# State space stage of a decoder: output projection and next norm moved into the next batch's loop, input weights in pieces, gate products in halves

## Chip, core and metric

One core of a Trainium2 chip. The metric is the device time of one launch in microseconds (us). The program has six stages, A to F; the change touches stage D alone, the state space layer (`mamba`).

## What is computed

For each of four batches of 512 rows and 512 columns, stage D computes this (cut from the reference; the rows are layer-normed first and the result is added to them):

```python
proj = jnp.einsum('blh,eh->bel', x, Win)              # Win: 2048 x 512
hs, gate = (proj[:, :DI], proj[:, DI:])               # DI = 1024
hs = _silu(conv4(hs) + bconv)                         # 4 taps along the row axis
ssm_p = jnp.einsum('bdl,pd->blp', hs, Wx)             # 128 + 16 + 16
dt_in, Bm, Cm = ssm_p[..., :R], ssm_p[..., R:R + N], ssm_p[..., R + N:]
dt = softplus(jnp.einsum('blr,dr->bld', dt_in, Wdt) + bdt)
h = exp(A * dt_t) * h + dt_t * B_t * hs_t             # 16 states a channel, 512 steps
y = sum_n(h * C_t) + hs * D
out = jnp.einsum('bdl,hd->blh', y * _silu(gate), Wout)
```

## The kernel before

Channels lie on the 128 partitions, in 8 blocks (d = 0 to 7), and the 512 rows of a batch on the free axis. A batch goes through these parts, in this order:

- **Norm and turn.** VectorE takes the row statistics (line 113), ScalarE the square root (136), VectorE normalises (124), TensorE turns the rows to columns (151) and ScalarE moves them to `xT` (142).
- **Input projection.** TensorE makes the eight blocks of `hs` (1296, 64 passes, since a float32 product is two passes), VectorE the four taps (1389, 1392), ScalarE the SiLU (1245). Then come the small products with `Wx` (1306), the spreading of B and C over all partitions through DRAM (1173, 1177), the products with `Wdt` (1312) and the softplus (1253 to 1262, 1401).
- **The loop of units.** 64 units, eight a block; a unit is two of the 16 states. I call the eight units of one block a step. ScalarE makes exp(A dt) in PSUM (1270), GpSimd the products dt hs B for two units at a time in a ring of six slots (1210), VectorE scans (1367). The scan is weighted by C, for units 0, 2 and 4 of a step by GpSimd (1219), for the others by VectorE (1373). TensorE adds the weighted units of a step with 32 passes of an identity (1330), and VectorE's `finish` adds hs D (1377). GpSimd's product for a pair of units waits until TensorE has summed the unit that had the slot six units ago (1208). Before unit 2 of each step TensorE makes the block of the gate in the other PSUM bank (1321, 8 passes); ScalarE copies it after its exponentials of unit 4 (1275).
- **The end of a batch.** Two SiLUs of the gate (1278), two products with y (1421), the output projection of 64 passes (1337) and four residual adds (1428), with the rows loaded and stored by SyncE (1184 to 1187). The norm of the next batch stands between the products and the adds in VectorE's order; TensorE turns the next rows after the output projection; the next input projection follows.

Each engine works through its own list, held together by semaphores. Batches 0 to 2 are one loop in the program, batch 3 is written out behind it. All weights are loaded once at the beginning of the stage (1166 to 1169) and stay.

In TensorE's order the end of a batch reads:

```python
                for i in range(TT):
                    for d in range(DC):
                        pe.wait_ge(yg_ready, 1 + 2 * b + d // 4 + 1)
                        last = pe.matmul(ps[:, 4 + i, :], gate[:, d, i * P:(i + 1) * P], w_out[:, d, :],
```

Of the kernel before, what the change touches and what calls it, by code (L numbers as in the profile page):

```python
# [1095 lines left out]
def mamba(nc, ps, ident, eps, x_in, x_out, dram):  # L1096


    with ExitStack() as ctx:
# [3 lines left out]
        ln = Columns(st, ps, ident, eps, xT, xn=ring[:, 4:6, :, :].rearrange("p s n t -> p (s n) t"))  # L1103
        w_in = st.sb("w_in", [P, HC, 2 * DI])
# [7 lines left out]
        gate = st.sb("gate", [P, DC, T])  # L1112
# [3 lines left out]
        u = st.sb("u", [P, 2, T])  # L1116
        dt_in, bc = u[:, 0, :], u[0:2 * NS, 1, :]
        soft = [ring[:, 2 * g:2 * g + 2, :, :].rearrange("p s n t -> p (s n) t") for g in range(2)]
        x = soft[0]
        col_in, x_in_s, x_out_s = st.sem("col_in"), st.sem("x_in"), st.sem("x_out")  # L1120
        w_in_in, w_x_in, w_out_in = st.sem("w_in_in"), st.sem("w_x_in"), st.sem("w_out_in")
# [24 lines left out]
        yg_ready = st.sem("yg_ready")  # L1146
# [14 lines left out]

        @block.sync
        def _(sp):
            sp.dma_start(ln.xn[:, :, :], rows_of(x_in, 0)).then_inc(rows_in, 16)
            sp.dma_start(col[:, :, :], dram["mb_cols"]).then_inc(col_in, 16)
            sp.dma_start(w_in[:, :, :], dram["WinT"].rearrange("(c p) e -> p c e", p=P)).then_inc(w_in_in, 16)
            sp.dma_start(w_x[:, :, :], dram["WxT"].rearrange("(c p) e -> p c e", p=P)).then_inc(w_x_in, 16)
            sp.dma_start(w_dt[:, :], dram["WdtT"]).then_inc(w_x_in, 16)
            sp.dma_start(w_out[:, :, :], dram["WoutT"].rearrange("(c p) e -> p c e", p=P)).then_inc(w_out_in, 16)
# [11 lines left out]
            with sp.Fori(0, B - 1) as b:  # L1181
                spread(b)
                sp.wait_ge(summed, 1 + NU * (b + 1))
                sp.dma_start(ln.xn[:, :, :], rows_of(x_in, b + 1)).then_inc(rows_in, 16)
                sp.dma_start(x[:, :, :], rows_of(x_in, b)).then_inc(x_in_s, 16)
                sp.wait_ge(added, 1 + TT * b + TT)
                sp.dma_start(rows_of(x_out, b), x[:, :, :]).then_inc(x_out_s, 16)
            spread(B - 1)
            sp.wait_ge(summed, 1 + NU * B)
            sp.dma_start(x[:, :, :], rows_of(x_in, B - 1)).then_inc(x_in_s, 16)  # L1190
# [3 lines left out]

        @block.gpsimd
        def _(pool):
            with pool.Fori(0, B) as b:

                def times_hs(d):
                    pool.wait_ge(dt_ready, 1 + 2 * b + 2)  # L1200
# [1465 lines left out]
```

## Time and profile before

| | |
|---|---|
| median of 3 runs | 5311.63 us (5309.43 to 5312.28) |
| the profiled execution | 5303.98 us, its span 5302.2 us |
| stage D in the span | about 1030 to 2393 us |
| granted TensorE clock, mean | 0.916 |
| busy in the span: PE, DVE, ACT, POOL | 81%, 55%, 35%, 29% |

PE is TensorE, PEld its loading of weights, DVE VectorE, ACT ScalarE, POOL GpSimd, SPq the queue of SyncE. A row of the timeline gives the start, the duration, the engine, the line, the operation and how many instructions are merged in it; in square brackets stands how long the engine had been idle and what ended that. Busy shares are over all six stages, so for one stage the rows of its own stretches are needed. The granted clock is told in shares of full speed.

### The profile page before, as it was taken

The numbers are of one execution on the slowest core, as the hardware profiler recorded it, in microseconds if no ns is written. First come the engines' busy times: TensorE is split into PE (matmuls) and PEld (weight loads), VectorE is DVE, ScalarE is ACT, GpSimd is POOL, SyncE is SP. The second block draws the span as 40 slices with busy tenths as digits, with TensorE's granted clock in tenths as the row PEclk, the third lists the DMA queues.
The fourth block names the chain that finished last, engine by engine and source line by source line (L and its number), as shares of the span: only waits on it lengthen the run. The fifth ranks groups of instructions, "written<-read, shape, count | busy, mean of one in ns | idle before, by whom it ended". The sixth has DMA issues, their size and how long they took to land. (4 is left out here: it accounts for less than half of the span.)

```text
span 5302.2 us, 52057 instructions
## 1 busy us (share of the span) xinstructions
PE 4299.9 (81%) x13839; PEld 2179.1 (41%) x13854; DVE 2891.8 (55%) x4193; ACT 1872.7 (35%) x3146; POOL 1548.2 (29%) x1188
## 2 busy tenths in 40 slices
PE   7997434467777677677999999999995589999996
PEld 3443212222323223233554554554553355555553
DVE  7873388569487594875544554653653732222222
ACT  3432256344333333333543542552541012222221
POOL 0100000059195491960000000000000366666653
PEclk9998767789889899898999999999998699999998
DMA  2113401210200102003000000000003058888866
GB/s 96 55 48 129 153 8 40 89 64 0 88 0 24 64 0 88 0 10 125 8 33 17 9 32 17 9 14 35 1 1 143 0 135 198 201 203 203 195 131 159
DMA packets 169146, 374.26 MB, mean 71 GB/s; under 512 B 12560, under 2 KB 48016, under 8 KB 161680
## 3 DMA queue, kind: packets, MB, share of 16 engines
q1 hardware_dynamic: 125968, 271.54, 15.0%
q0 software_dynamic: 43008, 100.69, 9.8%
q8 instruction: 78, 1.28, 0.1%
q14 instruction: 92, 0.75, 0.0%
HBM read 274.66 MB, written 97.52 MB: 70 GB/s over the span
## 5 line engine op out<-in xcount | busy, mean ns | idle before, releaser
L1330 PE MATMUL ps<-mb_ring,ident 128*128 128x512 f32 x1024 | 546.8, 683 | 317.0 <-POOL mb_ring L1219 273.4
L1984 POOL TENSOR_SCALAR rt_at_row<-rt_count,rt_slot_row 128x128 f32<-128x128 f32 x128 | 83.1, 667 | 1851.0 <-DVE rt_entry L2252 1849.9
L1210 POOL TENSOR_TENSOR mb_ring<-mb_u,mb_bcs 128x2048 f32<-128x2048 f32 x128 | 577.8, 4517 | 31.3 <-PE ps L1330 30.5
L2507 PE MATMUL ps<-sp_w_gu,sp_xgT 128*128 x1536 | 529.7, 488 | 2.7 <-ACT sp_xgT L2458 2.5
L1330 PEld LDWEIGHTS ps<-mb_ring,ident 128*128 128x128 f32 x1024 | 210.3, 215 | 651.0 <-POOL mb_ring L1219 300.2
L1270 ACT ACTIVATE ps<-mb_dt,mb_neg_a 128x511 f32<-128x511 f32 x512 | 329.5, 681 | 324.4 <-DVE ps L1367 233.8
L1580 ACT ACTIVATE ca_prob<-ps,ca_ntop,ca_q_scale 128x640 f32<-128x640 f32 (+3 forms) x256 | 267.6, 1045 | 417.4 <-DVE ca_ntop L1790 335.8
L1703 PE MATMUL ps<-ca_pT,ca_v 128*128 128x512 f32 (+3 forms) x1024 | 410.9, 526 | 0.6 <-ACT ca_pT L1591 0.5
L1367 DVE TENSOR_TENSOR_SCAN ps<-ps,mb_ring 128x1024 f32<-128x1024 f32 x160 | 367.4, 2296 | 60.4 <-ACT ps L1270 54.9
L2525 PE MATMUL ps<-sp_w_d,sp_hidT 96*128 x768 | 361.2, 593 | 0.0
L2436 POOL DMA_INDIRECT out_rows<-sp_y,sp_out_idx x192 | 308.2, 1605 | 175.3 <-POOL sp_out_idx L2430 160.4
L2507 PEld LDWEIGHTS ps<-sp_w_gu,sp_xgT 128*128 128x128 f32 x1536 | 277.9, 191 | 157.8 <-issue 6.1
L2557 DVE TENSOR_TENSOR sp_hid<-ps,sp_act_g 128x192 f32<-128x192 f32 x192 | 68.7, 358 | 496.1 <-ACT sp_act_g L2467 496.1
L1786 DVE TENSOR_REDUCE ca_top<-ps 128x1 f32<-128x640 f32 (+3 forms) x256 | 261.3, 1021 | 78.2 <-PE ps L1683 78.0
L2549 DVE TENSOR_SCALAR sp_y<-ps,ex_slot_share 128x512 f32<-128x512 f32 x192 | 144.1, 751 | 263.8 <-PE ps L2525 235.5
L2458 ACT ACTIVATE sp_xgT<-ps 128x512 f32<-128x512 f32 x192 | 114.7, 597 | 472.3 <-PE ps L2496 472.1
L1678 PE MATMUL ps<-ca_kT,ca_qT 128*128 128x512 f32 x512 | 263.5, 596 | 3.9 <-ACT ca_kT L1572 3.9
L1661 PE MATMUL ps<-ca_wq,ca_xT 128*128 128x512 f32 x512 | 234.8, 603 | 13.6 <-issue 11.7
L1693 PE MATMUL ps<-ident,ca_prob 128*128 128x128 f32 x1664 | 225.9, 274 | 22.3 <-DVE ca_prob L1799 22.3
L1367 DVE TENSOR_TENSOR_SCAN mb_ring<-ps,mb_ring 128x1024 f32<-128x1024 f32 x96 | 218.6, 2277 | 45.6 <-POOL mb_ring L1210 45.6
L1693 PEld LDWEIGHTS ps<-ident,ca_prob 128*128 128x128 f32 x1664 | 195.2, 141 | 113.0 <-issue 83.4
L2425 POOL DMA_INDIRECT sp_xg<-xn_rows,sp_idx x192 | 193.6, 1009 | 155.1 <-POOL sp_idx L2421 145.3
(398 smaller groups left out, 7294.5 us busy)
## 6 DMA issues: line engine op xcount, KB each, us to landing
sp_w_gu<-in_guT SPq DMA_DIRECT2D x64, 768.0 KB, 6.8
mb_bcs<-bc_rows SPq DMA_DIRECT2D x32, 1024.0 KB, 11.7
sp_w_d<-in_downT SPq DMA_DIRECT2D x64, 384.0 KB, 8.9
ctx_kv<-tm_kv SPq DMA_DIRECT2D x32, 256.0 KB, 2.1
mb_ring<-residual SPq DMA_DIRECT2D x8, 1024.0 KB, 5.7
sp_parts<-out_rows SPq DMA_DIRECT2D x8, 1024.0 KB, 7.6
tm_x_rows<-in_x SPq DMA_DIRECT2D x4, 1024.0 KB, 5.2
tm_ctxT<-in_ctxT SPq DMA_DIRECT2D x4, 1024.0 KB, 5.5
```

The costliest lines, as they stand in the source:

```text
L1210: pool.tensor_tensor(ring[:, s:s + 2, :, :].rearrange("p s n t -> p (s n) t"), u[:, d % 2, :].rearrange("p (a t) -> p a t", a=1).to_broadc ...
L1270: last = act.activation(da(k)[:, i, 1:], dt[:, d, 1:], ACT.Exp, scale=neg_a[:, d, 2 * j + i:2 * j + i + 1])
L1330: last = pe.matmul(ps[:, d % 2, :], ident, slot(k)[:, i, :], start=(j == 0 and i == 0), stop=(j == PU - 1 and i == 1))
L1367: dve.tensor_tensor_scan(h, da(k).rearrange("p n t -> p (n t)"), db, 0.0, ALU.mult, ALU.add).then_inc(scanned, 1)
L1580: act.activation(prob[:, k % 2, 0:w], ps[:, 2 * (k % 2):2 * (k % 2) + 2, :].rearrange("p a n -> p (a n)")[:, 0:w], ACT.Exp, bias=ntop[:, k ...
L1678: pe.matmul(ps[:, 2 * (k % 2), :], q, kT[:, h // HG, 0:MEM], start=True, stop=True)
L1693: last = pe.transpose(ps[:, 4 + half, a * P:(a + 1) * P], prob[:, k % 2, m * P:(m + 1) * P], ident)
L1703: last = pe.matmul(ps[:, 6 + h % 2, s0:T], v[:, m, h // HG * DH:(h // HG + 1) * DH], pT[h % 2][:, m, s0:T], start=(m == 0), stop=(m == KT ...
L1786: own.inc(dve.tensor_reduce(top[:, k % 2:k % 2 + 1], ps[:, 2 * (k % 2):2 * (k % 2) + 2, :].rearrange("p a n -> p (a n)")[:, 0:w], AX.X, AL ...
L2436: pool.indirect_dma_start(out_rows[s % ACCS], bass.IndirectOffsetOnAxis(ap=out_idx[s][:, 0:1], axis=0), y[s][:, :], None, compute_op=ALU.a ...
L2507: last = pe.matmul(ps[:, 2 + s % 2, 0:2 * FI], xgT[:, s % 2, c, :], w_gu[:, w * HC + c, :], start=(c == 0), stop=(c == HC - 1))
L2525: last = pe.matmul(ps[:, 6 + s % 2, :], hidT[:, s % 2, a, :], w_d[:, w * 2 + a, :], start=(a == 0), stop=(a == 1))
```

## The change

The output projection of batch b, its residual adds, loads and stores go into steps 0 to 3 of batch b + 1, one 128-row tile a step, in two halves, ahead of the sums of units 5 and 6. They use the PSUM bank of the gate, which is free from the copy on. Only the last batch's output projection stays at the end. The statistics of the next batch's rows are taken at unit 4 of step 5, the square root by ScalarE at unit 2 of step 6, and the rows are normalised at unit 6 of step 6, in a buffer of their own. The input weights lie in six buffers of 256 KB (a piece is one block of 128 outputs) and are loaded again in every batch. The gate product of a step is made in two halves, before units 2 and 3, and copied after unit 5. There are twelve gate blocks in place of eight. GpSimd multiplies the first four with y, VectorE the other four. The loops over batches are written out.

The diff without its unchanged lines and without the declarations of semaphores:

```diff
@@ -1100,8 +1100,9 @@
-        ln = Columns(st, ps, ident, eps, xT, xn=ring[:, 4:6, :, :].rearrange("p s n t -> p (s n) t"))
-        w_in = st.sb("w_in", [P, HC, 2 * DI])
+        ln = Columns(st, ps, ident, eps, xT)
+        WP, GS = 6, 12
+        w_in = st.sb("w_in", [P, WP, HC, P])
@@ -1109,16 +1110,19 @@
-        gate = st.sb("gate", [P, DC, T])
+        gates = st.sb("gates", [P, GS, T])
+        x = st.sb("x", [P, 2, H])
-        x = soft[0]
...
+        x_end = soft[0]
@@ -1143,7 +1147,7 @@
...
@@ -1159,14 +1163,27 @@
+        def gate(b, d, n=1):
+            s = (DC * b + d) % GS
+            return gates[:, s:s + n, :]
+
+        def piece(b, e):
+            m = 2 * DC * b + e
+            return m % WP, 1 + 16 * (m // WP + 1)
+
-            sp.dma_start(ln.xn[:, :, :], rows_of(x_in, 0)).then_inc(rows_in, 16)
-            sp.dma_start(col[:, :, :], dram["mb_cols"]).then_inc(col_in, 16)
-            sp.dma_start(w_in[:, :, :], dram["WinT"].rearrange("(c p) e -> p c e", p=P)).then_inc(w_in_in, 16)
-            sp.dma_start(w_x[:, :, :], dram["WxT"].rearrange("(c p) e -> p c e", p=P)).then_inc(w_x_in, 16)
-            sp.dma_start(w_dt[:, :], dram["WdtT"]).then_inc(w_x_in, 16)
-            sp.dma_start(w_out[:, :, :], dram["WoutT"].rearrange("(c p) e -> p c e", p=P)).then_inc(w_out_in, 16)
+            w_pieces = dram["WinT"].rearrange("(c p) (k e) -> k p c e", p=P, e=P)
+
+            def load_piece(b, e):
+                if e >= DC + WP:
+                    sp.wait_ge(gate_psum, 1 + DC * b + e - DC - WP + 1)
+                elif e >= WP:
+                    sp.wait_ge(hs_psum, 1 + DC * b + e - WP + 1)
+                elif b:
+                    sp.wait_ge(gate_psum, 1 + DC * (b - 1) + DC + e - WP + 1)
+                s = piece(b, e)[0]
+                sp.dma_start(w_in[:, s, :, :], w_pieces[e]).then_inc(w_in_in[s], 16)
@@ -1178,24 +1195,54 @@
-            with sp.Fori(0, B - 1) as b:
+            def load_x(b, i):
+                sp.wait_ge(x_out_s[i % 2], 1 + 16 * (2 * b + i // 2))
+                sp.dma_start(x[:, i % 2, :], rows_of(x_in, b)[:, i, :]).then_inc(x_in_s[i % 2], 16)
+
+            def store_x(b, i):
+                sp.wait_ge(added, 1 + TT * b + i + 1)
+                sp.dma_start(rows_of(x_out, b)[:, i, :], x[:, i % 2, :]).then_inc(x_out_s[i % 2], 16)
+
+            sp.dma_start(ln.xn[:, :, :], rows_of(x_in, 0)).then_inc(rows_in, 16)
+            sp.dma_start(col[:, :, :], dram["mb_cols"]).then_inc(col_in, 16)
+            for e in range(WP):
+                load_piece(0, e)
+            sp.dma_start(w_x[:, :, :], dram["WxT"].rearrange("(c p) e -> p c e", p=P)).then_inc(w_x_in, 16)
+            sp.dma_start(w_dt[:, :], dram["WdtT"]).then_inc(w_x_in, 16)
+            sp.dma_start(w_out[:, :, :], dram["WoutT"].rearrange("(c p) e -> p c e", p=P)).then_inc(w_out_in, 16)
+            for b in range(B):
+                for e in range(WP, DC + WP):
+                    load_piece(b, e)
-                sp.wait_ge(summed, 1 + NU * (b + 1))
-                sp.dma_start(ln.xn[:, :, :], rows_of(x_in, b + 1)).then_inc(rows_in, 16)
-                sp.dma_start(x[:, :, :], rows_of(x_in, b)).then_inc(x_in_s, 16)
-                sp.wait_ge(added, 1 + TT * b + TT)
-                sp.dma_start(rows_of(x_out, b), x[:, :, :]).then_inc(x_out_s, 16)
-            spread(B - 1)
+                if b + 1 < B:
+                    sp.wait_ge(ln.turned, 1 + HC * (b + 1))
+                    sp.dma_start(ln.xn[:, :, :], rows_of(x_in, b + 1)).then_inc(rows_in, 16)
+                if b:
+                    load_x(b - 1, 0)
+                    load_x(b - 1, 1)
+                load_piece(b, DC + WP)
+                load_piece(b, DC + WP + 1)
+                for i in range(TT):
+                    if b:
+                        store_x(b - 1, i)
+                        if i < 2:
+                            load_x(b - 1, i + 2)
+                    if b + 1 < B:
+                        load_piece(b + 1, i)
+                if b + 1 < B:
+                    for e in range(TT, WP):
+                        load_piece(b + 1, e)
-            sp.dma_start(x[:, :, :], rows_of(x_in, B - 1)).then_inc(x_in_s, 16)
+            sp.dma_start(x_end, rows_of(x_in, B - 1)).then_inc(x_end_in, 16)
-            sp.dma_start(rows_of(x_out, B - 1), x[:, :, :]).then_inc(x_out_s, 16)
-            sp.wait_ge(x_out_s, 1 + 16 * B)
+            sp.dma_start(rows_of(x_out, B - 1), x_end).then_inc(x_end_out, 16)
+            for s in range(2):
+                sp.wait_ge(x_out_s[s], 1 + 32 * (B - 1))
+            sp.wait_ge(x_end_out, 17)
-            with pool.Fori(0, B) as b:
-
+            def batch(b):
@@ -1227,24 +1274,24 @@
+                pool.wait_ge(gate_ready, 1 + 2 * b + 1)
+                pool.wait_ge(y_read, 1 + DC * b + 4)
+                pool.tensor_tensor(gate(b, 0, 4), gate(b, 0, 4), hs[:, 0:4, :], ALU.mult).then_inc(yg_p, 1)
+
+            for b in range(B):
+                batch(b)
-
-            def columns(b):
-
-                ln.scalar_sd(act, b)
-                act.wait_ge(gate_psum, 1 + DC * b)
-                ln.scalar_move(act, b)
-
-            def batch(b):
+            ln.scalar_sd(act, 0)
+            ln.scalar_move(act, 0)
+            for b in range(B):
-                act.wait_ge(x_out_s, 1 + 16 * b)
@@ -1270,32 +1317,47 @@
-                    if j == 4:
+                    if j == 5:
-                        act.activation(gate[:, d, :], ps[:, (d + 1) % 2, :], ACT.Copy).then_inc(gate_moved, 1)
+                        act.activation(gate(b, d), ps[:, (d + 1) % 2, :], ACT.Copy).then_inc(gate_moved, 1)
+                    if d == 6 and j == 2 and b + 1 < B:
+                        ln.scalar_sd(act, b + 1)
-                    act.activation(gate[:, 4 * g:4 * g + 4, :], gate[:, 4 * g:4 * g + 4, :], ACT.Silu).then_inc(gate_ready, 1)
-
-            columns(0)
-            with act.Fori(0, B - 1) as b:
-                batch(b)
-                columns(b + 1)
-            batch(B - 1)
+                    act.activation(gate(b, 4 * g, 4), gate(b, 4 * g, 4), ACT.Silu).then_inc(gate_ready, 1)
+                if b + 1 < B:
+                    ln.scalar_move(act, b + 1)
-                pe.wait_ge(w_in_in, 17)
-                pe.wait_ge(added, 1 + TT * b)
+                    s, n = piece(b, c)
+                    pe.wait_ge(w_in_in[s], n)
-                        last = pe.matmul(ps[:, 2 + c % 6, :], w_in[:, h, c * P:(c + 1) * P], xT[:, h, :],
+                        last = pe.matmul(ps[:, 2 + c % 6, :], w_in[:, s, h, :], xT[:, h, :],
+
+            def gate_products(b, d, hh):
+                s, n = piece(b, DC + d)
+                if hh[0] == 0:
+                    pe.wait_ge(w_in_in[s], n)
+                for h in hh:
+                    last = pe.matmul(ps[:, (d + 1) % 2, :], w_in[:, s, h, :], xT[:, h, :],
+                                     start=(h == 0), stop=(h == HC - 1))
+                if hh[-1] == HC - 1:
+                    last.then_inc(gate_psum, 1)
+
+            def out_products(b, i, bank, dd):
+                for d in dd:
+                    last = pe.matmul(ps[:, bank, :], gate(b, d)[:, 0, i * P:(i + 1) * P], w_out[:, d, :],
+                                     start=(d == 0), stop=(d == DC - 1))
+                if dd[-1] == DC - 1:
+                    last.then_inc(o_ready, 1)
@@ -1311,16 +1373,24 @@
+                pe.wait_ge(w_out_in, 17)
-                    pe.wait_ge(y_read, 1 + DC * b + max(d - 1, 0))
+                    if b and 1 <= d <= TT:
+                        pe.wait_ge(added, 1 + TT * (b - 1) + d)
-                            for h in range(HC):
-                                last = pe.matmul(ps[:, (d + 1) % 2, :], w_in[:, h, DI + d * P:DI + (d + 1) * P],
-                                                 xT[:, h, :], start=(h == 0), stop=(h == HC - 1))
-                            last.then_inc(gate_psum, 1)
+                            gate_products(b, d, (0, 1))
+                        if j == 3:
+                            gate_products(b, d, (2, 3))
+                        if b and d < TT and j == 5:
+                            pe.wait_ge(gate_moved, 1 + DC * b + d + 1)
+                            pe.wait_ge(yg_p, 1 + b)
+                            pe.wait_ge(yg_v, 1 + b)
+                            out_products(b - 1, d, (d + 1) % 2, range(0, 4))
+                        if b and d < TT and j == 6:
+                            out_products(b - 1, d, (d + 1) % 2, range(4, 8))
@@ -1330,27 +1400,21 @@
-                pe.wait_ge(w_out_in, 17)
-                for i in range(TT):
-                    for d in range(DC):
-                        pe.wait_ge(yg_ready, 1 + 2 * b + d // 4 + 1)
-                        last = pe.matmul(ps[:, 4 + i, :], gate[:, d, i * P:(i + 1) * P], w_out[:, d, :],
-                                         start=(d == 0), stop=(d == DC - 1))
-                    last.then_inc(o_ready, 1)
-
-            def turn_rows(b):
-                pe.wait_ge(y_read, 1 + DC * b)
-                ln.tensor(pe, b)
-
-            turn_rows(0)
-            with pe.Fori(0, B - 1) as b:
+
+            ln.tensor(pe, 0)
+            for b in range(B):
-                turn_rows(b + 1)
-            batch(B - 1)
+                if b + 1 < B:
+                    pe.wait_ge(y_read, 1 + DC * b + DC)
+                    ln.tensor(pe, b + 1)
+            pe.wait_ge(yg_p, 1 + B)
+            pe.wait_ge(yg_v, 1 + B)
+            for i in range(TT):
+                out_products(B - 1, i, 4 + i, range(DC))
-            own = Chain(dve, v_own, 29)
+            own = Chain(dve, v_own)
@@ -1377,14 +1441,24 @@
-            def layer_norm(b):
+            def add(b, i):
+                dve.wait_ge(x_in_s[i % 2], 1 + 16 * (2 * b + i // 2 + 1))
+                dve.wait_ge(o_ready, 1 + TT * b + i + 1)
+                dve.tensor_tensor(x[:, i % 2, :], ps[:, (i + 1) % 2, :], x[:, i % 2, :], ALU.add).then_inc(added, 1)
+
+            def statistics(b):
-                ln.vector(dve, own, b, ln.xn)
-
-            def batch(b, last_one=False):
+                ln.statistics(dve, own, ln.xn).then_inc(ln.var_ready, 1)
+
+            def normalise(b):
+                dve.wait_ge(ln.sd_ready, 1 + b + 1)
+                ln.normalise(dve, own, ln.xn, ln.xn).then_inc(ln.xn_ready, 1)
+
+            def batch(b):
-                    dve.wait_ge(yg_ready, 1 + 2 * b)
+                    dve.wait_ge(yg_p, 1 + b)
+                    dve.wait_ge(yg_v, 1 + b)
@@ -1404,6 +1478,7 @@
+                    d, j = k // PU, k % PU
@@ -1411,29 +1486,28 @@
-                    if k % PU == 2 and k >= PU:
-                        finish(b, k // PU - 1)
+                    if b and j == 0 and 1 <= d <= TT:
+                        add(b - 1, d - 1)
+                    if j == 2 and d:
+                        finish(b, d - 1)
+                    if b + 1 < B and (d, j) == (5, 4):
+                        statistics(b + 1)
+                    if b + 1 < B and (d, j) == (6, 6):
+                        normalise(b + 1)
-                for g in range(2):
-                    dve.wait_ge(gate_ready, 1 + 2 * b + g + 1)
-                    dve.tensor_tensor(gate[:, 4 * g:4 * g + 4, :], gate[:, 4 * g:4 * g + 4, :],
-                                      hs[:, 4 * g:4 * g + 4, :], ALU.mult).then_inc(yg_ready, 1)
-                if not last_one:
-                    layer_norm(b + 1)
-                dve.wait_ge(x_in_s, 1 + 16 * b + 16)
-                for i in range(TT):
-                    dve.wait_ge(o_ready, 1 + TT * b + i + 1)
-                    dve.tensor_tensor(x[:, i, :], ps[:, 4 + i, :], x[:, i, :], ALU.add).then_inc(added, 1)
-
-            layer_norm(0)
-            with dve.Fori(0, B - 1) as b:
-                own.turn(b)
+                dve.wait_ge(gate_ready, 1 + 2 * b + 2)
+                dve.tensor_tensor(gate(b, 4, 4), gate(b, 4, 4), hs[:, 4:8, :], ALU.mult).then_inc(yg_v, 1)
+
+            statistics(0)
+            normalise(0)
+            for b in range(B):
-                own.end()
-            own.turn(B - 1)
-            batch(B - 1, True)
+            dve.wait_ge(x_end_in, 17)
+            for i in range(TT):
+                dve.wait_ge(o_ready, 1 + TT * (B - 1) + i + 1)
+                dve.tensor_tensor(x_end[:, i, :], ps[:, 4 + i, :], x_end[:, i, :], ALU.add).then_inc(added, 1)

```

## Rows read from the trace of the kernel before

**Rows 1.** Timeline, all engines, from batch 0 to batch 1 (start us, us, ...).

```profile
1348.22 0.75 DVE L1377 SCALAR_TENSOR_TENSOR mb_hs<-mb_hs,mb_col,ps 128x512 f32<-128x512 f32 x1 [3.92 <-PE ps L1330]
...
1351.35 29.21 PE L1337 MATMUL ps<-mb_w_out,mb_gate 128*128 128x512 f32 x64 [3.17 <-DVE mb_gate L1421]
...
1379.97 0.15 PEld L151 LDWEIGHTS ps<-ident,mb_ring 128*128 128x128 f32 x1 [0.24 <-issue]
...
1383.69 27.73 PE L1296 MATMUL ps<-mb_xT,mb_w_in 128*128 128x512 f32 x64 [0.86 <-ACT mb_xT L142]
```

**Rows 2.** Timeline, the same places from batch 1 to 2 and from 2 to 3.

```profile
1681.29 0.75 DVE L1377 SCALAR_TENSOR_TENSOR mb_hs<-mb_hs,mb_col,ps 128x512 f32<-128x512 f32 x1 [2.08 <-PE ps L1330]
...
1716.98 27.73 PE L1296 MATMUL ps<-mb_xT,mb_w_in 128*128 128x512 f32 x64 [0.86 <-ACT mb_xT L142]
...
2017.30 0.75 DVE L1377 SCALAR_TENSOR_TENSOR mb_hs<-mb_hs,mb_col,ps 128x512 f32<-128x512 f32 x1 [3.88 <-PE ps L1330]
...
2052.61 27.70 PE L1296 MATMUL ps<-mb_xT,mb_w_in 128*128 128x512 f32 x64 [0.73 <-issue]
```

**Rows 3.** Groups by line, units of batch 1 (busy us, mean ns, idle before and releaser).

```profile
L1210 POOL TENSOR_TENSOR mb_ring<-mb_u,mb_bcs 128x2048 f32<-128x2048 f32 x31 | 140.0, 4516 | 7.5 <-PE ps L1330 7.5
...
L1367 DVE TENSOR_TENSOR_SCAN ps<-ps,mb_ring 128x1024 f32<-128x1024 f32 x40 | 91.8, 2296 | 14.5 <-ACT ps L1270 13.6
L1270 ACT ACTIVATE ps<-mb_dt,mb_neg_a 128x511 f32<-128x511 f32 x124 | 79.8, 681 | 80.6 <-DVE ps L1367 57.9 <-DVE mb_ring L1367 22.7
L1219 POOL TENSOR_TENSOR mb_ring<-mb_ring,mb_bcs 128x1024 f32<-128x1024 f32 x24 | 56.3, 2347 | 0.0
...
L1373 DVE TENSOR_TENSOR mb_ring<-ps,mb_bcs 128x1024 f32<-128x1024 f32 x40 | 48.4, 1210 | 0.6
...
L1201 POOL TENSOR_TENSOR mb_u<-mb_dt,mb_hs 128x512 f32<-128x512 f32 x7 | 8.9, 1267 | 0.0
```

**Rows 4.** Idle time ahead of GpSimd's line 1210 in the whole stage (us, times).

```profile
  PE ps L1330: 30.5, 28
```

**Rows 5.** Timeline, GpSimd, one step of batch 0.

```profile
1209.08 4.51 POOL L1210 TENSOR_TENSOR mb_ring<-mb_u,mb_bcs 128x2048 f32<-128x2048 f32 x1 [1.06 <-PE ps L1330]
...
1228.33 2.35 POOL L1219 TENSOR_TENSOR mb_ring<-mb_ring,mb_bcs 128x1024 f32<-128x1024 f32 x1
...
1236.22 4.51 POOL L1210 TENSOR_TENSOR mb_ring<-mb_u,mb_bcs 128x2048 f32<-128x2048 f32 x1 [1.06 <-PE ps L1330]
```

**Rows 6.** Timeline, TensorE, beginning of the stage.

```profile
1042.05 1.56 PEld L151 LDWEIGHTS ps<-ident,mb_ring 128*128 128x128 f32 x8 [23.22 <-issue]
...
1046.75 29.62 PE L1296 MATMUL ps<-mb_xT,mb_w_in 128*128 128x512 f32 x64 [0.86 <-ACT mb_xT L142]
```

**Rows 7.** Timeline, ScalarE's table load and VectorE's norm, batch 0 to batch 1.

```profile
1342.23 1.28 ACT L136 ACT_TABLE_LOAD   x1
...
1354.03 2.47 DVE L113 BATCH_NORM_STATS2 mb_ln_stats<-mb_ring 128x6 f32<-128x512 f32 x4 [0.53 <-DMA mb_ring<-residual]
...
1356.64 0.28 DVE L117 BATCH_NORM_AGGREGATE mb_ln_mv<-mb_ln_stats 128x2 f32<-128x6 f32 x3
...
1357.59 1.91 DVE L124 TENSOR_SCALAR mb_ring<-mb_ring,mb_ln_mv,mb_ln_rstd 128x512 f32<-128x512 f32 x4
```

**Rows 8.** Timeline, TensorE, the step of rows 5.

```profile
1230.74 7.11 PE L1330 MATMUL ps<-mb_ring,ident 128*128 128x512 f32 x12 [3.08 <-POOL mb_ring L1219]
1238.65 1.98 PE L1330 MATMUL ps<-mb_ring,ident 128*128 128x512 f32 x4 [0.80 <-DVE mb_ring L1373]
```

**Rows 9.** Busy time in a short stretch: PE, PEld, DVE, ACT, POOL, then PEclk.

```profile
1232.05:1233.55 1.50, 1.50 (x3) 0.53 (x2) 1.47 (x2) 0.19 (x1) 1.50 (x1) 0.50 0.00 0
```

**Rows 10.** DMA issues: times, KB each, median us to landing.

```profile
ctx_kv<-tm_kv SPq DMA_DIRECT2D x32, 256.0 KB, 2.1
...
mb_w_x<-in_WxT SPq DMA_DIRECT2D x1, 640.0 KB, 16.4
```

More of the change, by code:

```diff
@@ L1116, in mamba @@
         u = st.sb("u", [P, 2, T])
+        x = st.sb("x", [P, 2, H])
         dt_in, bc = u[:, 0, :], u[0:2 * NS, 1, :]
         soft = [ring[:, 2 * g:2 * g + 2, :, :].rearrange("p s n t -> p (s n) t") for g in range(2)]
-        x = soft[0]
-        col_in, x_in_s, x_out_s = st.sem("col_in"), st.sem("x_in"), st.sem("x_out")
-        w_in_in, w_x_in, w_out_in = st.sem("w_in_in"), st.sem("w_x_in"), st.sem("w_out_in")
+        x_end = soft[0]
+        col_in = st.sem("col_in")
+        x_in_s, x_out_s = [st.sem(f"x_in{s}") for s in range(2)], [st.sem(f"x_out{s}") for s in range(2)]
+        x_end_in, x_end_out = st.sem("x_end_in"), st.sem("x_end_out")
+        w_in_in, w_x_in, w_out_in = [st.sem(f"w_in_in{s}") for s in range(WP)], st.sem("w_x_in"), st.sem("w_out_in")
         rows_in = st.sem("rows_in")
@@ L1145, in mamba @@
         y_read = st.sem("y_read")
-        yg_ready = st.sem("yg_ready")
+        yg_v, yg_p = st.sem("yg_v"), st.sem("yg_p")
         o_ready, added, v_own = st.sem("o_ready"), st.sem("added"), st.sem("v_own")
```

## The prediction

> **What bounds the kernel now.** I read the slices of the whole span first, to place the state space stage, then the timeline at the seams between its four batches, then the groups by line inside one batch, and last the timeline of one of the eight steps of a batch (a step is one block of 128 channels, d, with its eight units j = 0 to 7). Outside this stage nothing is edited, so the other stages are taken as they are.
>
> At a seam everything stands in one line. The last `finish` of batch 0 ends at 1348.97; VectorE multiplies gate and output; TensorE runs the 64 passes of the output projection in 29.21 us; then it turns the next rows, and the next input projection begins at 1383.69 [rows 1]. From the end of the last `finish` to that start it is 34.72 us, and at the other two seams 1716.98 - 1682.04 = 34.94 and 2052.61 - 2018.05 = 34.56 [rows 2]: 104.2 us in all. GpSimd and most of ScalarE are idle meanwhile.
>
> Inside a batch GpSimd is the bound: four outer products of 4.52 us, three weightings of 2.35 and one of 1.27 make 26.4 us of a step, and it waits only for TensorE's sums, 28 times, 30.5 us in all [rows 3, 4]. A step is 1236.22 - 1209.08 = 27.14 us [rows 5]. VectorE has 8 scans of 2.29, 5 weightings of 1.21 and one `finish` of 0.75: 25.1 us, so about 2 us of slack a step [rows 1, 3].
>
> **The output projection in the loop.** The 192 passes of batches 0 to 2 leave the seam, and 16 of them go into each of steps 0 to 3 of the next batch: 12 steps. A warm pass costs 27.73 / 64 = 0.433 us [rows 1], so eight cost 3.47. TensorE has 32 sum passes and 8 gate passes a step, 17.3 us, and with 16 more 24.3 of 27.1: it fits, but not where it is put. The first eight stand ahead of the sum of unit 5, and GpSimd's product for units 2 and 3 of the next step needs the buffers of units 4 and 5. Now: the weighting of unit 4 ends at 1228.33 + 2.35 = 1230.68, the waiting product starts at 1236.22, 5.54 later, of which GpSimd waits 1.06 [rows 5]. Then: sum of unit 4 (4 passes, 1.73), half a projection (3.47), sum of unit 5 (1.73): 6.93, so 1.4 more than now. The second half (to 10.4), sums of units 6 and 7 (to 13.9) end just as GpSimd wants their buffers (6.9 + 4.5 + 2.35 = 13.8): hidden, with nothing to spare. 12 x 1.4 = **+17 us**. Its bounds: nothing, if TensorE's later work catches up, and 12 x 6.93 = 83 if no pass is hidden. I take the stepped value since each of its terms is a row.
>
> VectorE's four residual adds (0.69 each at the seam) move to j = 0 of steps 1 to 4. They wait for the second half, 10.4 us after the weighting of unit 4, while VectorE would be free at about 7.9 (product 4.5, scan 2.2, weighting 1.2): a wait of 2.5 plus 0.7, with the next scans queued behind it. By stepping on, VectorE's scan of unit 4 ends near 21.8, just when GpSimd has finished the product, the small one and the weighting of unit 2 behind it (13.8 + 4.5 + 1.3 + 2.3 = 21.9). Cost nil; bounds 0 and 12 x 0.7 = 8. The weighting by C of ready gates moves half to GpSimd, which is idle after its last unit; the other half ends at 1351.3 as now, ahead of the first convolution.
>
> **The seam after the change.** After the last `finish` come only the transposes and the moves to columns: from the first weight load at 1379.97 to 1383.69 it is 3.72 us warm [rows 1], and 1046.75 - 1042.05 = 4.70 at half clock in batch 0, where the projection behind it takes 29.62 against 27.73 us [rows 1, 6]. So a seam costs between 3.8 and 6.7 us. I take 5.0: the sums run up to the start of the last `finish` [rows 1], which speaks for warm, yet the long run of projection passes is gone from in front of the transposes. 104.2 - 15 = **-89 us** (bounds -84 and -93).
>
> **The norm in the loop.** Statistics take 2.9 us (1354.03 to 1356.92), the four normalising instructions 1.91 and a reciprocal ahead of them some 0.2 [rows 7], 2.1 in all. VectorE is put late by that in steps 5 and 6 and has 2 us of slack in each; GpSimd is ahead by whole buffers. Stepped on, only the sum of unit 7 after the normalising comes about half a microsecond late. ScalarE pays the square root and two table loads of 1.28 [rows 7], 2.9 us; it idles 80.6 us a batch in front of its exponentials [rows 3], so they fit. I take 1 us a batch, **+3**; bounds 0 and 3 x 5 = 15. The four normalising instructions take 1.91 / 4 = 0.48 us for 512 float32, 0.93 ns each; the weightings of the same engine need 1.21 us for 1024, 1.18 ns each [rows 3, 7]. By the Trainium skill, page SBUF — State Buffer, section Who interferes with whom, a one-input instruction in a two-port mode takes the port pair that VectorE shares with GpSimd, and the other engine blocks fully; in the seam GpSimd was idle, in the loop it is the bound. By that rule the sum would be 3 x 1.9 = 5.7 us higher; no row of this kernel shows the two together.
>
> **Gate products in halves, copy at j = 5.** Now TensorE idles 3.08 us ahead of unit 4 and then runs at half clock: 12 passes take 7.11 instead of 5.2 us [rows 8], the granted clock at 0.50, the lower level of 1.2 GHz [rows 9]. That is the wait of 1.09 us (30.5 / 28) that GpSimd has. The second gate half (4 passes, 1.73) moves behind the sum of unit 2, so that the idle time shrinks to about 1.35; but when unit 4 is warm, the idle time ahead of unit 7, now 0.80 [rows 8], grows to some 2.8. Whether the clock still falls I can't read here; by the page TensorE: Matmul & The Clock Gate of the Trainium skill, section What's actually happening, activity releases the throttle, which only repeats this question. Of the 28 waits 12 are counted above; of the 16 others I take half away: 8 x 1.09 = **-9** (bounds 0 and -17). ScalarE's wait for the gate product holds the scan of unit 5 for 13.6 us a batch [rows 3]; that goes, and a shorter one at unit 6 comes (the second half ends about 3.5 us after the weighting of unit 2, the exponential 2 us later): GpSimd isn't touched. Nil.
>
> **Weights in pieces.** 16 pieces of 256 KB a batch replace one load of 4 MB; nothing is resident. A piece is asked for one product after its buffer's, with five products (17 us) until its use, in the gate part more than four steps. The 256 KB stores of the first stage land in 2.1 us, and the 640 KB of short rows landed 16.4 us after issue behind 4 MB of others [rows 10]. So it is hidden; the upper bound, the input projection of each of three batches waiting 16.4 us once, is 49 us. The order of SyncE's queue: a late x store holds the next pieces, but these are due a batch later. Begin and end of the stage stay: the first projection starts with the columns, and the last batch's output projection starts behind the same `finish` and the same 2.3 us product. The loops over batches are written out; in front of the input projection nothing stands at the jump but the wait for the columns [rows 1, 2]: nil.
>
> **Sum.** -89 + 17 + 3 - 9 = -78 us. The profiled execution took 5303.98 (span 5302.2); the median of the runs is 5311.63, 7.65 more. -78 on the median: about **5233 us**.
>
> **Rivals.**
> 1. *TensorE's order costs more*: the sums behind projection passes run at half clock or the adds push VectorE out of step, 3.5 to 5 us a step more than counted. For it: zero spare in the step above, and TensorE at 24.3 of 27. Against: with so much work TensorE has no long idle time. -84 + 12 x 5 + 3 = -21, or with 3.5 a step -39 us: 5273 to 5291. Chance 0.17.
> 2. *The loop hides all and warms up*: -93 - 17 + 0 = -110, with the stepped +17 back -93: 5202 to 5218. For it: one cold stretch less; against: the 6.93 us chain is in order on one engine. Chance 0.13.
> 3. *The seam isn't emptied*: the first projection of a batch waits 16.4 us for a piece, as the short rows did [rows 10]: -78 + 49 = -29, 5283. For it only the new dependence, against it the five products of lead. Chance 0.05.
> 4. *Slower*: no projection pass is hidden and all run at half clock. GpSimd then waits 12 x 13.9 = 166 us, against 84 at the seams: +82, 5394. It turns when a step loses more than 84 / 12 = 7 us. Against: a warm step has the passes' room. Chance 0.03, another 0.02 for about no change.
>
> The forecast has the remaining 0.60, with 5218 to 5252 as its own bounds. The range 5210 to 5275 takes in most of rivals 2 and 3 and the edge of 1. A measurement of this kernel tells 0.2% (11 us) from no change: faster 0.95, same 0.02, slower 0.03.
>
> **What would show it.** Right: first input projections of batches 1 to 3 some 5 us after the last `finish`; GpSimd's wait about 2.4 us in steps 1 to 4 and 0 to 1.1 elsewhere; steps of 28.5 and 26.2 to 27.1 us. Wrong: TensorE waiting for weight pieces, GpSimd's 4.52 us product longer beside the normalising, half clock in steps with projection passes, seams above 10 us.

## The result, and the profile after

The changed kernel takes 5253.25 us (median of 4 runs, 5250.42 to 5256.97) against 5310.53 us (4 runs): ratio 0.9895, 95% interval 0.9882 to 0.9908. That is 57 us less; 78 were forecast.

From here on I go by the time of the stage, from SyncE's first issue in it to the issue of its last store, since nothing outside the stage was edited. Before it is 2384.40 - 1030.08 = 1354.3 us, after 2329.62 - 1033.90 = 1295.7: 58.6 less, the whole of the difference. These are readings of one profiled execution of each kernel. A step time below is the distance of two starts of `finish`.

The seam, in the timeline of the changed kernel from batch 0 to batch 1 (start us, us, engine, line ...):

```profile
1353.10 0.75 DVE L1441 SCALAR_TENSOR_TENSOR mb_hs<-mb_hs,mb_col,ps 128x512 f32<-128x512 f32 x1 [2.08 <-PE ps L1400]
...
1353.90 0.86 PEld L151 LDWEIGHTS ps<-ident,mb_ln_xn 128*128 128x128 f32 x8 [1.67 <-DVE mb_hs L1441]
...
1354.61 1.08 ACT L142 ACTIVATE mb_xT<-ps 128x512 f32<-128x512 f32 x2 [5.55 <-PE ps L151]
...
1357.09 0.30 PEld L1341 LDWEIGHTS ps<-mb_xT,mb_w_in 128*128 128x128 f32 x2 [0.92 <-ACT mb_xT L142]
```

From the end of the last `finish` at 1353.85 to the input projection it is 3.24 us, at the others 3.23 and 3.22, where [rows 1, 2] had 34.7 on average. The granted clock is 1.00 from 1350 to 1384, and the input projection takes 27.73 us.

A step with projection passes, timeline of GpSimd in batch 1:

```profile
1514.62 2.35 POOL L1266 TENSOR_TENSOR mb_ring<-mb_ring,mb_bcs 128x1024 f32<-128x1024 f32 x1
1516.93 4.53 POOL L1257 TENSOR_TENSOR mb_ring<-mb_u,mb_bcs 128x2048 f32<-128x2048 f32 x1
1524.31 4.52 POOL L1257 TENSOR_TENSOR mb_ring<-mb_u,mb_bcs 128x2048 f32<-128x2048 f32 x1 [2.86 <-PE ps L1400]
```

and TensorE's list in the same step:

```profile
1517.03 1.98 PE L1400 MATMUL ps<-mb_ring,ident 128*128 128x512 f32 x4 [1.37 <-POOL mb_ring L1266]
1518.85 3.60 PE L1357 MATMUL ps<-mb_w_out,mb_gates 128*128 128x512 f32 x8
1522.28 1.88 PE L1400 MATMUL ps<-mb_ring,ident 128*128 128x512 f32 x4
1524.00 3.60 PE L1357 MATMUL ps<-mb_w_out,mb_gates 128*128 128x512 f32 x8
1527.43 3.60 PE L1400 MATMUL ps<-mb_ring,ident 128*128 128x512 f32 x8
```

The weighting of unit 4 (1514.62) is followed by its sum (1517.03), half a projection (1518.85), the sum of unit 5 (1522.28), and with the end of that GpSimd's product starts, after a wait of 2.86 us, where [rows 5] has 1.06. The step is 29.03 us.

Where the norm now stands, the timeline of all engines in step 6 of batch 0:

```profile
1310.90 9.14 POOL L1257 TENSOR_TENSOR mb_ring<-mb_u,mb_bcs 128x2048 f32<-128x2048 f32 x2
...
1311.98 0.15 DVE L121 RECIPROCAL mb_ln_rstd<-mb_ln_sd 128x4 f32<-128x4 f32 x1
...
1312.17 9.06 DVE L124 TENSOR_SCALAR mb_ln_xn<-mb_ln_xn,mb_ln_mv,mb_ln_rstd 128x512 f32<-128x512 f32 x4
...
1321.16 1.21 DVE L1437 TENSOR_TENSOR mb_ring<-ps,mb_bcs 128x1024 f32<-128x1024 f32 x1
...
1327.05 2.35 POOL L1266 TENSOR_TENSOR mb_ring<-mb_ring,mb_bcs 128x1024 f32<-128x1024 f32 x1 [7.01 <-DVE mb_ring L1431]
```

Four normalising instructions fill 9.06 us; in [rows 7] they took 1.91. VectorE's next weighting comes at 1321.16, and GpSimd then waits 7.01 us for VectorE's scan. The step is 35.86 us. The first two of the four and the two products of GpSimd beside them, one by one (timelines of a single engine):

```profile
1310.90 4.51 POOL L1257 TENSOR_TENSOR mb_ring<-mb_u,mb_bcs 128x2048 f32<-128x2048 f32 x1
1315.36 4.68 POOL L1257 TENSOR_TENSOR mb_ring<-mb_u,mb_bcs 128x2048 f32<-128x2048 f32 x1
```

```profile
1312.17 3.52 DVE L124 TENSOR_SCALAR mb_ln_xn<-mb_ln_xn,mb_ln_mv,mb_ln_rstd 128x512 f32<-128x512 f32 x1
1315.61 4.71 DVE L124 TENSOR_SCALAR mb_ln_xn<-mb_ln_xn,mb_ln_mv,mb_ln_rstd 128x512 f32<-128x512 f32 x1
```

The first ends at 1315.69, 0.28 us after the product that ran when it came; the second ends at 1320.32, 0.28 us after the next product, which had started before it. The other two take 0.53 us each, as GpSimd has nothing more to do then. The line's own view (count, min/median/max ns; 12 of the 16 are in the loop of units):

```profile
L124 DVE TENSOR_SCALAR mb_ln_xn<-mb_ln_xn,mb_ln_mv,mb_ln_rstd x16: 531/542/4712, 1044.0 to 1956.4; 128x512 f32<-128x512 f32 x16
```

The longest, 4.71 us, is as long as the product of GpSimd beside it (4.68); ten of the sixteen last 0.53 to 0.55 us.

The weights in pieces, from the table of DMA issues, and the whole list of what TensorE waited for in the stage:

```profile
mb_w_in<-in_WinT SPq DMA_DIRECT2D x64, 256.0 KB, 2.7
```

```profile
PE ps L1400 <- POOL mb_ring L1266: 215.5, 81, 30.0
PE ps L1400 <- DVE mb_ring L1437: 85.8, 47, 8.2
PE ps L151 <- DVE mb_ln_xn L124: 23.7, 1, 23.7
PE ps L1368 <- ACT mb_hs L1293: 15.8, 4, 4.0
PE ps L1357 <- DVE mb_gates L1501: 3.3, 1, 3.3
PE ps L1374 <- ACT mb_u L1297: 2.7, 4, 0.7
PE ps L1341 <- ACT mb_xT L142: 2.7, 4, 0.7
PE ps L151 <- DVE mb_hs L1441: 2.5, 3, 0.8
PE ps L151 <- ACT mb_xT L142: 0.8, 3, 0.3
```

A piece lands in 2.7 us, and no wait for a DMA is among TensorE's. Now the sum, interval by interval between input projections and the 32 `finish` of each kernel, in us (a plain step has neither projection passes nor statistics nor norm):

| part | forecast | measured |
|---|---|---|
| three seams | -89 | 9.7 - 104.2 = -94.5 |
| steps with projection passes (9 intervals between `finish`, and what lies ahead of the first in batches 1 to 3) | +17 | 19.4 + 7.1 = +26.5 |
| the two steps with statistics and norm, three batches | +3 | +26.9 |
| plain steps (-6.4), ends of batches (-8.6), ahead of the first `finish` in batch 0 (-2.1) | -9 | -17.2 |
| beginning and end of the stage | 0 | -0.3 |
| sum | -78 | -58.6 |

### The profile page after: what moved, and what is told of

The parts are those of the page before. It is cut to its first block and busy times, and to the rows that moved or that the text cites. A ratio compares the mean times of both kernels' runs of the same rounds, so it can differ in the third digit from the quotient of the medians.

```text
span 5255.2 us, 51242 instructions
## 1 busy us (share of the span) xinstructions
PE 4272.6 (81%) x13839; PEld 2169.4 (41%) x13854; DVE 2896.8 (55%) x4189; ACT 1872.0 (36%) x3146; POOL 1567.4 (30%) x1192
## 5 line engine op out<-in xcount | busy, mean ns | idle before, releaser
L1400 PE MATMUL ps<-mb_ring,ident 128*128 128x512 f32 x1024 | 521.9, 646 | 301.8 <-POOL mb_ring L1266 215.5
L1400 PEld LDWEIGHTS ps<-mb_ring,ident 128*128 128x128 f32 x1024 | 195.9, 202 | 617.8 <-issue 346.9
L1665 ACT ACTIVATE ca_pT<-ps 128x512 f32<-128x512 f32 (+3 forms) x512 | 233.8, 511 | 3.7 <-PE ps L1767 3.7
```

Source lines behind the costliest of these rows:

```text
L1400: last = pe.matmul(ps[:, d % 2, :], ident, slot(k)[:, i, :], start=(j == 0 and i == 0), stop=(j == PU - 1 and i == 1))
```

## Experiments

Each kernel is edited from the changed one unless told otherwise; its stage time stands against 1295.7 us. Each time is that of a single profiled execution, but for the launch times of experiment 11. Stretches whose code is the same in the changed kernel and in experiments 1 to 7 and 11 tell the scatter: from the input projection of batch 0 to its first `finish` they took 112.6 to 115.4 us, from the last `finish` to the last store 31.7 to 34.7. So two or three us of a stage time can't be laid to an edit. Theory A is that VectorE's normalising instructions and GpSimd's products hold each other up; its rivals stand in the expectations.

**1. The norm at the seam.**

```diff
-                    if b + 1 < B and (d, j) == (6, 6):
-                        normalise(b + 1)
                 times_c(b, NU - 1)
                 finish(b, DC - 1)
+                if b + 1 < B:
+                    normalise(b + 1)
```

> The normalising of the next batch's rows goes from unit 6 of step 6 to behind the batch's last finish, where GpSimd is idle; the statistics stay in the loop. Theory A (VectorE's four normalising instructions and GpSimd's products hold each other up, 8 to 9 us instead of 1.9): they take 1.9 us again, the step that they leave falls from about 35.7 to 26 us, each of three seams grows from 3.2 to 5.4 us, and the stage is 20 to 24 us shorter. Rival B (the loop is only short of VectorE time, the rest of the loss sits in the steps with projection passes): the step falls by the 2.1 us of work, the seam grows by the same, no gain.

```profile
1345.29 1.91 DVE L124 TENSOR_SCALAR mb_ln_xn<-mb_ln_xn,mb_ln_mv,mb_ln_rstd 128x512 f32<-128x512 f32 x4
```

The four take 1.91 us again, the step falls from 35.86 to 26.80 in batch 0, and the stage to 1282.2 us, 13.5 less. That is short of the 20 to 24 expected, since the seams grow to 6.4 us, 1 us more than I had counted, and the steps fall by 9.1, 7.9 and 6.0 (batches 0 to 2) rather than 10. The sign and the duration are theory A's; rival B had no gain.

**2. Other work of the same length in its place.**

```diff
+                    if b + 1 < B and (d, j) == (6, 6):
+                        for i in range(TT):
+                            dve.bn_stats(spare[:, i, :], ln.xn[:, i, :])
```

> As norm_seam, but in the place of the normalising stand four further statistics instructions (2.47 us, one input, 6 values written), whose results nothing uses. Theory A: they run beside GpSimd at 2.5 us, and the step costs at most 1 to 2 us more than in norm_seam. Rival B (any 2 us at that place puts VectorE out of step and costs 9 us): the step stays at about 35 us.

Timelines of VectorE and of GpSimd:

```profile
1310.10 2.45 DVE L1498 BATCH_NORM_STATS2 mb_spare<-mb_ln_xn 128x6 f32<-128x512 f32 x4
```

```profile
1309.02 8.99 POOL L1258 TENSOR_TENSOR mb_ring<-mb_u,mb_bcs 128x2048 f32<-128x2048 f32 x2
```

Beside two products of GpSimd the four take 2.45 us, as alone (2.47 in [rows 7]). The steps at that place are 29.01 and 30.83 us in batches 0 and 1, 2.2 us longer than in experiment 1 (26.80, 28.61), and batches 0 to 2 are 2.8, 3.8 and 3.8 us longer from input projection to last `finish` (batch 3, where the edit has no part, is 1.6 longer too). The stage is 1294.5 us, 12.3 more than in experiment 1. So there is less slack than the theory's "1 to 2 us": VectorE work so near to the end of a batch is paid in full. But a step doesn't reach the 34.6 to 36.6 us of the changed kernel: the place alone doesn't do it.

**3. The same instructions in another form.** They also write out a sum of each row here, which changes the normalised rows of all batches: this kernel is read for its time alone.

```diff
+                    last = dve.tensor_scalar(ln.xn[:, i, :], ln.xn[:, i, :], ln.mv[:, i, 0:1],
+                                             ln.rstd[:, i:i + 1], ALU.subtract, ALU.mult, accum_out=spare[:, i:i + 1])
```

> The normalising where the change has it, with the same four instructions in the form that also writes out a sum of each row, which nothing uses. Theory A in its sharper form (what meets GpSimd is a two-port mode of the one-input instruction, which this form lacks): the four take 2 to 4 us, not 8 to 9, and the step falls from about 35.8 to 27 to 29. Rival (any VectorE instruction with these operands is held up): no change.

Timeline of VectorE, then of GpSimd:

```profile
1307.92 2.30 DVE L1432 TENSOR_TENSOR_SCAN ps<-ps,mb_ring 128x1024 f32<-128x1024 f32 x1 [3.63 <-ACT ps L1318]
...
1310.31 0.81 DVE L1459 TENSOR_SCALAR_CACHE_REDUCE mb_ln_xn<-mb_ln_xn,mb_ln_mv,mb_ln_rstd 128x512 f32<-128x512 f32 x1
1311.04 0.08 DVE L1459 DVE_READ_ACCUMULATOR mb_ln_xn<-mb_ln_xn,mb_ln_mv,mb_ln_rstd 128x1 f32 x1
...
1312.50 0.80 DVE L1459 TENSOR_SCALAR_CACHE_REDUCE mb_ln_xn<-mb_ln_xn,mb_ln_mv,mb_ln_rstd 128x512 f32<-128x512 f32 x1
...
1313.23 1.22 DVE L1438 TENSOR_TENSOR mb_ring<-ps,mb_bcs 128x1024 f32<-128x1024 f32 x1
```

```profile
1307.93 8.99 POOL L1258 TENSOR_TENSOR mb_ring<-mb_u,mb_bcs 128x2048 f32<-128x2048 f32 x2 [0.54 <-PE ps L1401]
```

Four rows in 1313.23 - 1310.31 = 2.92 us, beside two products of GpSimd (8.99 us) that don't notice them. The step is 31.58, not 27 to 29. In this trace ScalarE, which had itself waited for the gate product (7.54 us, 5.75 in the changed kernel), kept the scan ahead of them waiting 3.63 us, 1.94 in the changed kernel, and GpSimd had lost its lead (it waits 0.54 us ahead of these products); why it had, no run tells. The stage is 1281.7 us, 14.0 less, of which 2.7 lie ahead of the first `finish` of batch 0, where nothing was edited.

**4. Two inputs from SBUF.**

```diff
+                    last = dve.scalar_tensor_tensor(ln.xn[:, i, :], ln.xn[:, i, :], ln.mv[:, i, 0:1],
+                                                    ln.rstd[:, i:i + 1].to_broadcast([P, H]), ALU.subtract, ALU.mult)
```

> The same place and result, but each of the four instructions reads a second input from SBUF (the reciprocal, spread over the row). If two inputs in SBUF need the port pair as well, the four take 8 to 10 us as in the change. Rival (only the one-input mode meets GpSimd): about 3 us.

```profile
1313.62 0.15 DVE L1455 RECIPROCAL mb_ln_rstd<-mb_ln_sd 128x4 f32<-128x4 f32 x1
1313.81 8.90 DVE L1458 SCALAR_TENSOR_TENSOR mb_ln_xn<-mb_ln_xn,mb_ln_mv,mb_ln_rstd 128x512 f32<-128x512 f32 x4
1322.63 1.21 DVE L1437 TENSOR_TENSOR mb_ring<-ps,mb_bcs 128x1024 f32<-128x1024 f32 x1
```

8.90 us, a step of 37.49, a stage of 1302.3. Ahead of the loop, in batch 0, with GpSimd idle, the same four take 2.74 us. So it isn't the mode of one input alone; two inputs in SBUF meet GpSimd as well. By the Trainium skill, page SBUF — State Buffer, section Who interferes with whom, VectorE and GpSimd share a pair of ports, taken for a whole instruction by one-input instructions in a two-port mode and, for reads, by those with two SBUF inputs, while the form that writes out its accumulator doesn't take it. These three runs agree: 9.06, 2.92 and 8.90 us.

**5. ScalarE normalises.** VectorE takes the reciprocal alone; ScalarE makes the shift (five small instructions) and the four rows, one a unit.

```diff
+                act.activation(nrstd[:, :], ln.rstd[:, :], ACT.Copy, scale=-1.0).then_inc(shift_ready, 1)
...
+                    last = act.activation(shift[:, i:i + 1], ln.mv[:, i, 0:1], ACT.Identity, scale=nrstd[:, i:i + 1])
...
+                last = act.activation(ln.xn[:, i, :], ln.xn[:, i, :], ACT.Identity,
+                                      scale=ln.rstd[:, i:i + 1], bias=shift[:, i:i + 1])
```

> ScalarE normalises the next rows (scale and shift by partition, four instructions of 0.6 us, one a unit, and five small ones ahead of them) in the idle time between its exponentials; VectorE only takes the reciprocal. Theory A: neither VectorE nor GpSimd is held up, the step is 26 to 27 us, the seam stays at 3.2: the stage is 26 to 30 us shorter than after the change. Rival: ScalarE's additions hold the exponentials up, 3 to 4 us a batch, a gain of only 15 to 20.

The stage is 1268.1 us, 27.6 less, with seams of 3.2 us. Of that 23.1 lie in the two steps with statistics and norm (9.1, 8.1 and 6.0 in batches 0 to 2), 3.9 in batch 3 and at the end of the stage, where the edit has no part. So the normalising where the change put it costs about 23 us, 7.7 a batch. Between the exponentials a normalised row takes 0.80 us:

```profile
1316.66 1.30 ACT L1337 ACTIVATE ps<-mb_dt,mb_neg_a 128x511 f32<-128x511 f32 x2 [1.52 <-DVE ps L1455]
1317.90 0.80 ACT L1305 ACTIVATE mb_ln_xn<-mb_ln_xn,mb_shift,mb_ln_rstd 128x512 f32<-128x512 f32 x1
1318.83 1.30 ACT L1337 ACTIVATE ps<-mb_dt,mb_neg_a 128x511 f32<-128x511 f32 x2
```

**6. The projection in quarters.**

```diff
-                        if b and d < TT and j == 5:
-                            out_products(b - 1, d, (d + 1) % 2, range(0, 4))
-                        if b and d < TT and j == 6:
-                            out_products(b - 1, d, (d + 1) % 2, range(4, 8))
+                        if b and d < TT and j >= 4:
+                            out_products(b - 1, d, (d + 1) % 2, range(2 * j - 8, 2 * j - 6))
```

(the three waits ahead of the first half stand at unit 4.)

> The projection passes of a step in four quarters ahead of the sums of units 4, 5, 6 and 7, instead of two halves ahead of 5 and 6. If GpSimd's wait of 2.86 us in these steps is the in-order chain (sum of unit 4, half a projection, sum of unit 5), the first quarter falls into TensorE's idle 1.37 us, GpSimd's wait falls to about 1.0 to 1.3 and a step from 29.03 to about 27.2: the stage is 18 to 24 us shorter. Rival (the steps are long because TensorE has no room, or because VectorE waits 2.6 us for the finished projection tile): the steps stay at 29.

Timeline of GpSimd, a step of batch 1:

```profile
1513.68 4.52 POOL L1257 TENSOR_TENSOR mb_ring<-mb_u,mb_bcs 128x2048 f32<-128x2048 f32 x1
1519.41 4.52 POOL L1257 TENSOR_TENSOR mb_ring<-mb_u,mb_bcs 128x2048 f32<-128x2048 f32 x1 [1.21 <-PE ps L1399]
...
1526.28 4.50 POOL L1257 TENSOR_TENSOR mb_ring<-mb_u,mb_bcs 128x2048 f32<-128x2048 f32 x1
```

The wait falls from 2.86 to 1.21 us as expected, the steps from 29.03 to 27.40. But the first interval of a batch stays at 28.9, and the stage is 1284.6, 11.1 less: half of what I had counted. The chain in TensorE's order is confirmed; I had multiplied it by twelve steps, and it shortened the second and third intervals by 1.6 and the fourth by 1.0. In the first interval the clock is in the way. TensorE at the same place of the first and the second step:

```profile
1474.45 3.07 PE L1399 MATMUL ps<-mb_ring,ident 128*128 128x512 f32 x4 [2.42 <-DVE mb_ring L1436]
```

```profile
1503.36 1.98 PE L1399 MATMUL ps<-mb_ring,ident 128*128 128x512 f32 x4 [2.43 <-DVE mb_ring L1436]
```

The granted clock is 0.50 from 1476 to 1478 and 1.00 from 1500 to 1508, and GpSimd waits 2.33 us for that chain in the one step, 1.21 in the other. It is so in batches 1 to 3 alike.

**7. A quarter of the passes.**

> Leaves out six of the eight products of every output tile of batches 0 to 2, so each step has 2 passes ahead of unit 5 and 2 ahead of unit 6 instead of 8 and 8. Chain theory: GpSimd's wait falls from 2.86 to about 0.3 and the twelve steps from 29.03 to about 26.3, the stage is 32 us shorter. Rival (waits for the adds and the bank, not the passes): the steps stay above 28.

```diff
-                            out_products(b - 1, d, (d + 1) % 2, range(0, 4))
+                            out_products(b - 1, d, (d + 1) % 2, (0,))
...
-                            out_products(b - 1, d, (d + 1) % 2, range(4, 8))
+                            out_products(b - 1, d, (d + 1) % 2, (7,))
```

1263.5 us, 32.2 less, the steps at 26.0 to 26.7, and GpSimd's wait in them 0.29. The semaphores, which are all still there, cost nothing by themselves; the passes do. VectorE's wait for the finished tile, 2.63 us in the changed kernel, is gone here too, so this run alone doesn't tell it from GpSimd's; experiment 6 does in part, where VectorE still waits 1.96 us in the steps that are 1.6 shorter.

**8. The gate product undivided**, copied after unit 5, and **9.** copied after unit 4.

```diff
-                            gate_products(b, d, (0, 1))
-                        if j == 3:
-                            gate_products(b, d, (2, 3))
+                            gate_products(b, d, (0, 1, 2, 3))
...
-                    if j == 5:
+                    if j == 4:
```

(the last pair in 9 alone.)

> The gate product undivided ahead of unit 2, the copy still after unit 5. If the halves are what keeps TensorE's clock up (idle time ahead of unit 4 is 3.1 us again instead of 1.4), half clock and GpSimd's wait of about 1.1 us come back in the steps without projection passes, 26.0 becomes 27.1, the stage is 10 to 18 us longer. Rival (the later copy is what helped): no change.

> The gate product undivided and the copy after unit 4, both as before the change; all else as after it. If only the halves matter, the same as gate_whole. Rival (the copy matters too, as it takes a wait from the scan of unit 5): longer again by some 1 us a step, up to 30 us in all.

1316.2 us, 20.5 more, and 1318.8, 23.1 more. It is the halves; the 2.6 us between the two lie within the scatter. But the loss isn't where I looked for it. TensorE in a step with projection passes of batch 1, and the stretch with the granted clock (the number after POOL's):

```profile
1488.01 3.00 PE L1398 MATMUL ps<-mb_ring,ident 128*128 128x512 f32 x4 [3.08 <-POOL mb_ring L1266]
1490.81 4.32 PE L1357 MATMUL ps<-mb_w_out,mb_gates 128*128 128x512 f32 x8
```

```profile
1489.00:1492.00 3.00, 3.00 (x5) 1.35 (x4) 2.66 (x2) 0.61 (x2) 3.00 (x1) 0.50 0.00 0
```

TensorE idles 3.08 us ahead of unit 4 again, the granted clock goes to 0.50, which is 1.2 GHz, and both the sum of unit 4 (3.00 us for 4 passes) and the half projection behind it (4.32 for 8) run at it in part:

```profile
1487.92 4.51 POOL L1257 TENSOR_TENSOR mb_ring<-mb_u,mb_bcs 128x2048 f32<-128x2048 f32 x1
1496.99 4.50 POOL L1257 TENSOR_TENSOR mb_ring<-mb_u,mb_bcs 128x2048 f32<-128x2048 f32 x1 [4.56 <-PE ps L1398]
```

So GpSimd waits 4.56 us instead of 2.86 and the step is 30.74 instead of 29.03. That wait stands in ten of the twelve steps (the first of batches 1 and 3 keeps its 2.86): 10 x 1.7 = 17 of the 20.5 us. Plain steps of batches 0 and 3 lose up to 1.2 us.

**10. The kernel before with its loops written out** (edited from the kernel before).

> The kernel before with only the loops over batches of this stage written out. If that part of the change is worth nothing, the stage stays at 1354.3 us within 2 us. Rival: the jump costs some us at each of three seams.

1360.2 against 1354.3 us, 5.9 more. Two seams are 1.2 and 1.5 us longer, as the 64 projection passes took 30.6 instead of 29.4 us there; the rest is spread over steps of 26 to 28 us whose half-clock stretches fell otherwise. Writing out brings nothing, and whether the 5.9 us are its price or the clock's chance isn't settled by one execution of each.

**11. ScalarE's norm and quarters together**, timed in five rounds.

> norm_scalar and out_quarters together. If the two losses are separate they add up: 27.6 + 11.1 = 39 us off the stage, 1257, and the kernel near 5215 us, 1.7 to 1.9% below the kernel before. Rival (one wait takes the place of the other): 28 to 32 us.

The stage is 1254.7 us, 41.0 less (27.6 + 11.1 = 38.7 were expected to add up). The kernel takes 5214.99 us (median of 5 runs) against 5304.68 for the kernel before (9 runs), ratio 0.9824 (0.9810 to 0.9838): 1.8% less.

## Why the prediction was right and where it was not

- **Seams.** Right in mechanism, and better than forecast: 3.2 us each, outside my 3.8 to 6.7. The clock was high. The warm bound of 3.7 us was read too long: its first weight load stands in [rows 1] 0.6 us ahead of the end of the output projection (1351.35 + 29.21 = 1380.56), and from that end to the next projection it is 3.13.
- **Projection in the loop.** The chain sum of unit 4, half a projection, sum of unit 5 is the one that sets GpSimd's wait (experiments 6 and 7). The wait was 2.86 instead of 2.4 us; the three pieces run 1514.62 + 2.35 to 1524.31 in 7.34 us where I stepped 6.93. I had gone for steps of 28.5 and they are 29.03; with what lies ahead of the first `finish` the term came to 26.5 us, 9.5 more than I took. VectorE's wait of 2.6 us for the projection tile was stepped as 2.5; that it costs nothing is likely by experiment 6, not shown.
- **The step that failed: the norm in the loop**, where I took "1 us a batch, +3; bounds 0 and 3 x 5 = 15". The two steps came out 26.9 us longer, outside my bounds. 23.1 of it is the normalising on VectorE (experiment 5); the 3.8 left are near my 3. The sum had nothing for VectorE and GpSimd meeting. Beside it I had priced the Trainium skill's rule (page SBUF — State Buffer, section Who interferes with whom) at 5.7 us, as GpSimd stopped for the 1.9 us of VectorE's work. It was the other way round: GpSimd was in its products almost without a pause, and a VectorE instruction of 0.48 us lasted until the end of the product beside it, 3.52 and 4.71 us. VectorE was 7.2 us late (9.06 against 1.91), far more than its slack of 2 us a step, and GpSimd then waited 7.01 us for it.
- **Gate in halves.** I took half of 17 us, as I couldn't read whether the clock would still fall. Plain steps came out at 25.9 to 26.8 us, so most of those waits went; with ends of batches and the beginning of batch 0 it is 17.2, the edge of my bounds. And I hadn't seen what it is worth in the steps with projection passes, 1.7 us in ten of twelve (experiment 8): without the halves my stepped chain, all of it at full clock, would have been wrong.
- **Weights in pieces, queue of SyncE, loops written out:** nothing, as forecast (experiment 10 for the last; for the pieces the list of waits, no run of its own).

The sum missed by 19.4 us: 24 for the norm and 9.5 for the projection steps on one side, 5.5 at the seams and 8 in plain steps and ends of batches on the other. That these partly cancel is luck. The time, 5253.25, lies within the stated range but just outside the forecast's own bounds (5218 to 5252). The prediction also says that its range takes in most of rival 3; at 5283 that rival lay outside it.

## What to carry to other kernels

Before an instruction is moved from an idle stretch into a loop, look up what the other engines do at that place, not only whether its own has room: here a short VectorE instruction lasted as long as the GpSimd instruction beside it, in two of the four forms tried (9.06 and 8.90 us for four; the statistics took 2.45 and the form with a row sum 2.92). In an in-order list, moved work costs what stands behind it; cut it so that its parts fall into idle gaps that are there already; halving the gate product also kept the clock up, which was worth 1.7 us in ten of twelve steps. And price a step by the wait that ends last in it, then multiply by the steps that have that wait, not by all.

## What the runs showed that I had not expected

- Four VectorE instructions of 0.48 us took 7.96 to 9.08 us beside GpSimd, while GpSimd's two products took 9.14 instead of 9.04: the instructions of one side alone grew. GpSimd paid later, when it waited 7.01 us for VectorE.
- The same arithmetic with a row sum written out took 2.92 us there: slower alone (0.73 a row), three times as fast beside GpSimd.
- Idle time of 3.08 us ahead of unit 4 was followed by a clock of 0.50 in the runs with the whole gate product; with 1.37 us ahead of it, it was not. After 2.42 us it was once followed by 0.50 and once, after 2.43, not (experiment 6): the length of one idle time doesn't decide it.
